# Spreading the dst-row fetches of the second layer evenly, with 16 slots instead of 13

## The diff under test

D_SLOTS goes from 13 to 16. To make room, four buffers of layer 2 (ZR, MSGT and M2, SRCT) are laid over buffers of layer 1 (H, HE, RT). During layer 1 GpSimd now fetches 32 dst groups (eight tiles) instead of 20 (five tiles), in even shares over turns 9 to 48 rather than one in every second turn. Right after layer 1 it fetches eight tiles, as before. In layer 2 the remaining 33 tiles (132 fetches) are dealt over all 46 turns of the loop, two or three a turn; before, 36 tiles (144 fetches) came four a turn, in the first 36 turns. SyncE issues only the window and the `h1` load of turn 0 during layer 1; the window and `h1` loads of turns 1 and 2 and the `x1t` loads of turns 0 and 1 now follow layer 1's last store.

```diff
@@ -292,7 +292,7 @@
             RX = fsb("RX", [P, 2, STATS])
             NMR = fsb("NMR", [P, 2, STATS])
 
-            Y_SLOTS, E_SLOTS, D_SLOTS = 3, 3, 13
+            Y_SLOTS, E_SLOTS, D_SLOTS = 3, 3, 16
             YD = fsb("YD", [P, Y_SLOTS, CHUNKS, D])
             YG = fsb("YG", [P, E_SLOTS, TILES, D])
             EA = fsb("EA", [P, E_SLOTS, 2, HALF_WINDOW])
@@ -302,10 +302,11 @@
             OHT = fsb("OHT", [P, 2, OHT_COLS])
             H1T = fsb("H1T", [P, 2, SUPER])
             SELT = fsb("SELT", [P, WINDOW])
-            SRCT = fsb("SRCT", [P, WINDOW])
-            MSGT = fsb("MSGT", [P, WINDOW])
-            M2 = fsb("M2", [P, WINDOW])
-            ZR = fsb("ZR", [P, 2, SUPER])
+
+
+            ZR = H[:, :, :, :].rearrange("p q j d -> p q (j d)")
+            MSGT, M2 = [HE[:, q, :, :].rearrange("p c d -> p (c d)") for q in range(2)]
+            SRCT = RT[:, 0:WINDOW]
 
             sem_stack.append(fast_sems)
             g_in = ring("g_in", G_SLOTS)
@@ -414,14 +415,14 @@
                     if t >= 0:
                         sp.wait_ge(h1_ready, t + 1)
                         sp.dma_start(h1_chunk[t], H1[:, t % S_SLOTS, :, :]).then_inc(h1_stored[t % S_SLOTS], 16)
-                    u, what = divmod(i - LOAD_FROM, 6)
-                    if 0 <= u < 3 and what == 0:
-                        load_window(u)
-                    if 0 <= u < 3 and what == 2:
-                        load_h1(u)
-                    if 0 <= u < 2 and what == 4:
-                        load_x1t(u)
-
+                    if i == LOAD_FROM:
+                        load_window(0)
+                    if i == LOAD_FROM + 4:
+                        load_h1(0)
+                for t in range(1, 3):
+                    load_window(t)
+                    load_h1(t)
+                    load_x1t(t - 1)
                 for i in range(NB + 1):
                     if 3 <= i + 3 < NB:
                         load_window(i + 3)
@@ -437,6 +438,8 @@
                 for s in range(2):
                     sp.wait_ge(out_stored[s], 16 * len(range(s, NB, 2)))
 
+            INSIDE = 4 * (D_SLOTS - 8)
+
             def fast_pool(pool):
                 def fetch_dst(t, c):
                     nc.gpsimd.indirect_dma_start(
@@ -462,8 +465,8 @@
                             .then_inc(g_in[t % G_SLOTS], 16)
                     nc.gpsimd.tensor_scalar(rel[:, t, :], PW[:, t, :, 2].bitcast(F32), float(t * SUPER), None,
                                             ALU.subtract).then_inc(rel_ready, 1)
-                    k = (t - DST_FROM) // 2
-                    if (t - DST_FROM) % 2 == 0 and 0 <= k < 4 * (D_SLOTS - 8):
+                    k = (t - DST_FROM) * INSIDE // (NB - DST_FROM)
+                    if t >= DST_FROM and k < (t + 1 - DST_FROM) * INSIDE // (NB - DST_FROM):
                         for s in range(S_SLOTS):
                             pool.wait_ge(h1_stored[s], 16 * len(range(s, k // 4 + 2, S_SLOTS)))
                         fetch_dst(k // 4, k % 4)
@@ -477,13 +480,16 @@
                     pool.wait_ge(h1_stored[s], 16 * len(range(s, NB, S_SLOTS)))
                 for t in range(E_SLOTS):
                     fetch_src(t)
+                k, left = 4 * D_SLOTS, 4 * (NB - D_SLOTS)
                 for t in range(NB - E_SLOTS):
                     pool.wait_ge(src_made, t + 1)
                     fetch_src(t + E_SLOTS)
-                    if t + D_SLOTS < NB:
-                        pool.wait_ge(sel_made, t + 1)
-                        for c in range(4):
-                            fetch_dst(t + D_SLOTS, c)
+                    upto = 4 * D_SLOTS - (-left * (t + 1) // (NB - E_SLOTS))
+                    while k < upto:
+                        if k % 4 == 0:
+                            pool.wait_ge(sel_made, k // 4 - D_SLOTS + 1)
+                        fetch_dst(k // 4, k % 4)
+                        k += 1
 
             def fast_vector(dve):
                 def pair_stats(t, k, rows):
```

## The program it belongs to

```python
h = relu(layernorm(x))                                   # layer 1
x = x + ((1 + eps) * h + segment_sum(h[src], dst)) @ W + b
h = relu(layernorm(x))                                   # layer 2
msg_in = concat([h[dst], h[src], edge_attr, u[0]], axis=1)
agg    = segment_sum(relu(msg_in @ W1.T + b1), dst)
x = x + relu(concat([h, agg, u[0]], axis=1) @ W2.T + b2)
```

## Baseline

| | |
|---|---|
| median of 3 runs | 1018.98 us (1016.44 to 1020.32) |
| the profiled execution's own time | 1014.42 us |
| span of the profile | 1012.6 us |
| PE, DVE, ACT, POOL busy in the span | 90%, 77%, 61%, 69% |
| layer 1, stretch 100 to 200 us | PE 94.56, DVE 98.64, ACT 99.32, POOL 75.21 us busy; DMA 93% |
| layer 2, stretch 600 to 700 us | PE 93.14, DVE 66.93, ACT 38.87, POOL 76.84 us busy; DMA 75% |
| PE in layer 2 waiting for YG at L813 | 23.1 us in 22 waits |

### Its profile

One profiled execution on the slowest core, in us unless ns is written; L12 is line 12 of the kernel. 1 busy time (PEld: TensorE's weight loads), 2 busy tenths in 40 slices (PEclk: granted clock), 3 DMA queues, 4 the chain that ended last, 5 costly groups with the idle time before them and its releaser, 6 DMA issues.

```text
span 1012.6 us, 17330 instructions
## 1 busy us (share of the span) xinstructions
PE 909.2 (90%) x4665; PEld 632.4 (62%) x4665; DVE 776.5 (77%) x2437; ACT 615.6 (61%) x1377; POOL 700.4 (69%) x743
## 2 busy tenths in 40 slices
PE   0599999999999999849999999999998999999997
PEld 0466666666666666537666666666666666666664
DVE  3799999999999999636677676766767666667784
ACT  0499999999999999824344443443433343344442
POOL 2777776777767667777777777777777777774500
PEclk9999999999999999959999999999999999999999
DMA  3579999998999999636878877777777777777763
GB/s 114 135 197 248 250 239 267 245 248 252 280 248 282 250 268 290 202 100 150 227 258 216 230 250 208 212 211 219 235 222 216 205 212 212 222 220 227 197 197 105
DMA packets 259746, 221.84 MB, mean 219 GB/s; under 512 B 66220, under 2 KB 229488, under 8 KB 259648
## 3 DMA queue, kind: packets, MB, share of 16 engines
q1 hardware_dynamic: 236464, 175.10, 59.7%
q0 software_dynamic: 22144, 45.40, 16.6%
q10 hardware_dynamic: 1040, 0.22, 0.1%
HBM read 143.56 MB, written 77.07 MB: 218 GB/s over the span
## 4 chain that ended last, share of the span: by engine, by line
POOL 34%; ACT 15%; issue 14%; DVE 13%; PE 12%; SPq 5%; DMA 4%; POOLq 0%; ACTq 0%; DVEq 0%
POOL YG L449 20%; POOL YS L442 12%; DVE ST L490 6%; ACT H L637 6%; ACT H L625 5%; DVE OH L539 3%; DMA YG<-h_scratch,pair_windows 3%; PE ps L776 3%; PE pw L798 3%; DVE HE L529 2%; ACT X1T L664 2%; PE ps L771 2%; POOL XG L459 2%; PE pw L820 1%; DVE RT L564 1%
## 5 line engine op out<-in xcount | busy, mean ns | idle before, releaser
L449 POOL DMA_INDIRECT YG<-h_scratch,pair_windows x245 | 250.6, 1023 | 93.7 <-issue 71.3
L459 POOL DMA_INDIRECT XG<-in_x_dram,pair_windows x245 | 239.5, 978 | 105.1 <-issue 80.8
L598 DVE STREAM_TRANSPOSE H1T<-YD 32x128 f32<-32x128 f32 x784 | 237.0, 302 | 10.1
L442 POOL DMA_INDIRECT YS<-h_scratch,pair_windows x196 | 193.0, 985 | 56.6 <-issue 56.5
L625 ACT ACTIVATE H<-XD,NMR,RX 128x128 f32<-128x128 f32 x392 | 163.6, 516 | 3.0 <-DVE NMR L519 1.6
L674 ACT ACTIVATE ZR<-ps,c_cols 128x1024 f32<-128x1024 f32 x49 | 54.6, 1114 | 166.5 <-PE ps L781 166.5
L637 ACT ACTIVATE H<-pw,NMR,RX 128x128 f32<-128x128 f32 x392 | 142.4, 470 | 3.3 <-DVE NMR L519 2.2
L721 PE MATMUL ps<-OH,HE 128*128 128x368 f32 (+1 forms) x392 | 126.1, 465 | 0.0
L776 PE MATMUL ps<-OH,M 128*128 128x368 f32 (+1 forms) x392 | 124.0, 459 | 0.0
L575 DVE TENSOR_SCALAR OHT<-DB,consts_sb 128x64 f32<-128x64 f32 x98 | 22.3, 290 | 130.7 <-DMA DB<-in_dst_dram 114.8
L734 PE MATMUL ps<-RT,w0s 128*128 128x512 f32 x196 | 98.1, 620 | 22.1 <-ACT RT L647 21.7
(11 more groups left out here) (94 smaller groups left out, 1569.7 us busy)
## 6 DMA issues: line engine op xcount, KB each, us to landing
XD<-in_x_dram SPq DMA_DIRECT2D x49, 512.0 KB, 5.8
x1t_scratch<-X1T SPq DMA_DIRECT2D x49, 512.0 KB
h_scratch<-H SPq DMA_DIRECT2D x49, 512.0 KB
YD<-h_scratch SPq DMA_DIRECT2D x49, 512.0 KB, 6.0
XR<-x1t_scratch SPq DMA_DIRECT2D x49, 512.0 KB
out_dram<-XR SPq DMA_DIRECT2D x49, 512.0 KB, 7.1
EA<-in_eaT_dram SPq DMA_DIRECT2D x98, 160.0 KB
XG<-in_x_dram,pair_windows POOLq DMA_INDIRECT x245
```

The lines of the kernel that those rows point to most:

```text
L442: nc.gpsimd.indirect_dma_start(out=YS[:, t % D_SLOTS, c, :], out_offset=None, in_=h1_dram[0:min(t + 2, NB) * SUPER, :], in_offset=bass.Ind ...
L449: nc.gpsimd.indirect_dma_start(out=YG[:, t % E_SLOTS, c, :], out_offset=None, in_=h1_dram, in_offset=bass.IndirectOffsetOnAxis(ap=PW[:, t, ...
L459: nc.gpsimd.indirect_dma_start(out=XG[:, t % G_SLOTS, c, :], out_offset=None, in_=x, in_offset=bass.IndirectOffsetOnAxis(ap=PW[:, t, c, 0: ...
L598: last = nc.vector.transpose(h1t[f:f + BLOCK, :, n:n + BLOCK], h1[n:n + BLOCK, :, f:f + BLOCK])
```

## On the chip

The kernel now needs 2.8% less time.

The changed kernel takes 988.3 us (median of 4 runs, 987.65 to 988.56) against 1017.71 us before (1010.56 to 1020.32); the ratio is 0.9721, with a 95% interval of 0.967 to 0.9772. In the two profiled executions the span goes from 1012.6 to 985.8 us, 26.8 us less. In the listings of the changed kernel the lines have moved by some numbers: XG is L462, YG L452, YS L445, the last product of z L782, and the ZR activation L680 (printed as H, over which ZR is now laid).

A forecast was written before the change was run, and what follows sets the result against it. It took GpSimd's fetches to bound layer 2 while dst rows were fetched, and TensorE at 10.81 us a turn after the change. It summed 1019 - 25 + 1 = 995 us, between 985 and 1007.

The forecast's parts named there:

- TensorE sets every turn, and the run of 48 steps shrinks from 544 to 519 us: Layer 2: GpSimd's 7.87 fetches take 10.5 us, below TensorE's 10.81 us a turn; 48 turns gain 25 us.
- The fear that this pace holds only with GpSimd and DMA lightly loaded: Layer 2: turns stay near 11.34 us with fetches spread to the end, boundary costs 5 us: 1024 us; no separate chance.
- While dst rows are fetched, the layer runs at GpSimd's pace: Layer 2 before the change: while dst fetches last, GpSimd and not TensorE sets the turn, about 1.33 us a fetch.
- The 11.95 us taken for a turn: Layer 2 before the change: 478.14 - 466.19 us between two turns' first src fetches, for nine fetches.
- Twelve more fetches fit into GpSimd's waits in layer 1: Layer 1: 12 more GpSimd fetches, 16 us, fit narrowly into the 24.0 us its gather waited for VectorE.
- At the boundary 1 us is lost: Outside layer 2's turns: layer 1 and boundary effects were together put at a loss of 1 us.
- Taking the loads out of layer 1: Layer 1, with DMA above 90% busy: removing the loads may return 1 or 2 us.
- The contention with the first gathers: Behind layer 1: the bunched loads compete with the first src gathers on the DMA engines, costing 1 to 4 us.
- dst fetches might push the first src fetch back by 1 us: Boundary: one or two more dst fetches in layer 1's last turns may delay the first src fetch about 1 us.
- The gap between the last store and the first src fetch before the change: Boundary: the first src fetch followed the last store of h1 by half a us, 435.82 to 436.08.
- the forecast's own terms for the boundary: Boundary: about 1 us for a later src fetch, 1 to 4 us for load contention, less 1 or 2 us returned.
- The base: Whole kernel before the change: the forecast subtracted its gain from 1019 us.

## Review

### Why the prediction was right in direction and range, and 7 us too high

The main cause of the gain of 29 us is the even deal of the dst fetches in the second layer. GpSimd issues every gather there; with nine a turn it took about 11.8 us and was slower than TensorE with its 10.82 us, with 8.13 a turn on average it is not. Edited alone into the kernel before, without the new slots and the moved loads, the deal took 989.46 us against 1015.08 us for the kernel before beside it; the whole change took 988.3 us. In that kernel the work is the same, 144 dst fetches: spread over 46 turns instead of 36, it sets no turn any more. The reverse, 16 slots and moved loads with the dst fetches still four a turn, took 1005.39 us against 1014.97 for the kernel before. Of the 29 us some 3 are scatter of the kernel before, whose median was 1017.71 us beside the change and 1015.08 and 1014.97 us when it was timed again; 26.8 us is what the two profiled executions differ by.

- **TensorE sets every turn, and the run of 48 steps shrinks from 544 to 519 us: right.** It is 518.7 us, with 45 of the 48 steps at 10.82 us, and TensorE has no wait for src rows after the first. The fear that this pace holds only with GpSimd and DMA lightly loaded fell: it held for 520 us, with GpSimd busy for 72% and DMA for 77 to 80% of the time between 600 and 900 us. The Trainium skill, page "Perfetto Trace Analysis", section "What 'DMA-bound' means", counts an issuing engine that is full of descriptor generation among the ways of being DMA-bound; the trace of before agrees, with GpSimd issuing almost without a pause at a DMA share of 75%.
- **While dst rows are fetched, the layer runs at GpSimd's pace: wrong for the first third.** The 11.95 us taken for a turn was the time between two of GpSimd's own fetches near 470 us; TensorE's turns there took 10.82 us, and did so for twelve steps until GpSimd's lead was gone. The 26 turns after that averaged 11.82 us, GpSimd's pace. The sum didn't suffer, since it was made from the first and last ZR and not from 11.95 us.
- **Twelve more fetches fit into GpSimd's waits in layer 1: right.** Layer 1's turns stayed at 7.80 us, and the wait of GpSimd's gather for VectorE between 50 and 390 us fell from 24.0 to 9.0 us. But they were not needed: with 13 slots and 20 early fetches, dealt evenly, the kernel took 987.56 us.
- **At the boundary 1 us is lost: the wrong sign.** It gained 1.1 us. Taking the loads out of layer 1 was put at 1 or 2 us; layer 1 ended 4.2 us sooner, and with the loads put back 6.2 us later than that. The contention with the first gathers was put at 1 to 4 us, and took 3.6: the gather needed 6.15 us beside the loads and 2.57 us when they were held back. That dst fetches might push the first src fetch back by 1 us showed only in part: it followed GpSimd's last dst fetch with no more than the usual 0.30 us, but started 3.8 us sooner, since the last store of `h1` was issued 4.2 us sooner. The gap between the last store and the first src fetch before the change, read as half a us, is 0.26 us (435.82 to 436.08), and the forecast's own terms for the boundary (1, plus 1 to 4, less 1 or 2) give a loss of 0 to 4 us, of which 1 was a choice.
- **The base was 4.6 us too high.** The terms came from a profiled execution of 1014.42 us and were taken off the median of 1018.98. Of the 6.7 us between 995 and 988.3, this is 4.6; the boundary is 2.1, layer 2 another 0.7, and the median after lies 0.65 us above its own profiled run of 987.65 us.

Holding the loads back until the first gather had landed made the kernel 990.37 us: VectorE then waited for turn 2's indices ahead of turn 0's transpose. So the boundary's gain was not to be had by that wait alone; another order of VectorE's work was not tried. Nor was the old deal with 16 slots and early loads: how much of the 9.6 us that slots and moved loads brought without the even deal (1005.39 us against 1014.97) is due to the slots, and how much to the sooner end of layer 1, stays open.

### What to carry to other kernels

A stream of requests that comes four a turn for three quarters of a loop and none after can set the pace while its engine is only three quarters busy; compare the cost of one turn's requests, issue included, with the turn of the engine it feeds, and spread them over the whole loop before buying more buffers. Read single turns, not one pair of rows or an average: a lead hides a bottleneck for many turns (here twelve), and the average mixes both. When a load moves away from a busy stage, look for what lands next to it: here 4.2 us won in layer 1 came out as 1.1 us.

### What the runs showed of the hardware

- An indirect DMA of 128 rows of 512 bytes held GpSimd for 0.94 us and then 0.30 us of issue, 1.25 us from one to the next in the undisturbed stretches. A fetch that started while VectorE's addition to XR ran (1.23 us) was held up: all 38 fetches of over 1.1 us in the kernel before, between 460 and 980 us, did so, and ended 0.80 to 0.83 us after the addition. So GpSimd's nine fetches took 11.8 us a turn, and they, not the transfers, limited the layer: dealt over more turns, the same fetches left TensorE at 10.82 us a turn.
- The landing of a gather depended on SyncE's loads beside it: 2.57 us from the last issue to TensorE without them, 6.15 us with twelve loads of 32 to 512 KB in flight. The Trainium skill, page "DMA: Bandwidth & Descriptors", section "Issuing engines are not separate DMA queues", says that DMAs of all issuing engines run on the same 16 engines and interleave; these two numbers agree.
- In the changed kernel TensorE's granted clock was 0.92 from 420 to 426 us and 0.50, the lower level (1.2 GHz), from 426 to 430 us, where it was busy for 0.98 us as layer 1 ran out. It was still 0.50 when work began again: the five transposes of the first gather took 1.33 us, at 443.44 us after a pause of 13.78 us, and 0.71 us one turn later, when the clock had risen (0.91 from 452 to 454 us).
- With GpSimd as the limit, runs of the kernel before scattered from 1010.3 to 1020.3 us and its late turns from 10.8 to 13.3 us; with TensorE as the limit the changed kernel's runs lay within 0.9 us.
